# Routing descent two rounds a tile, bit search two bits a tile, and two causal beats moved

**Profiler page.** The page is one execution under the profiler, slowest core; times in us unless marked ns, Lnnn a source line. Parts: engine busy times, 40 slices in busy tenths (PEclk is TensorE's granted clock), DMA queues, the critical chain, the costliest instruction groups (busy, mean ns, idle before and its releaser), DMA issues. The chain is left out here.

```text
span 2560.7 us, 42698 instructions
## 1 busy us (share of the span) xinstructions
PE 2333.6 (91%) x14763; PEld 1288.5 (50%) x14763; DVE 1836.3 (72%) x5284; ACT 1464.0 (57%) x3272; POOL 640.8 (25%) x559
## 2 busy tenths in 40 slices
PE   5899999999989999999986999999999987999994
PEld 2344444544444444445443566666666654555552
DVE  4877788787878878887773567676767863477676
ACT  2365676666666667666573466666664223565552
POOL 4100222211212112031121122222212135345613
PEclk8899999999999999999998999999999998999998
DMA  7543544426344453434412000000000003333323
GB/s 131 104 76 48 105 81 80 80 51 109 74 78 79 65 102 75 67 71 73 93 35 73 18 9 10 16 9 17 9 17 9 1 11 102 91 84 89 89 59 91
DMA packets 138565, 159.17 MB, mean 62 GB/s; under 512 B 23218, under 2 KB 108637, under 8 KB 138256
## 3 DMA queue, kind: packets, MB, share of 16 engines
q1 hardware_dynamic: 129136, 141.66, 27.7%
q0 software_dynamic: 9216, 14.78, 3.1%
HBM read 105.18 MB, written 61.74 MB: 65 GB/s over the span
## 5 line engine op out<-in xcount | busy, mean ns | idle before, releaser
L655 ACT ACTIVATE pf<-psT 128x512 f32<-128x512 f32 (+3 forms) x1536 | 671.8, 496 | 388.7 <-PE psT L984 295.7
L751 DVE CUSTOM_DVE_ANT_0 psS<-psS,mask_qk 128x128 f32<-128x128 f32 (+3 forms) x1024 | 495.1, 499 | 206.7 <-PE psS L972 203.7
L972 PE MATMUL psS<-ks,qs 96*128 96x512 bf16 (+3 forms) x1536 | 507.2, 334 | 40.6 <-DVE m L751 22.1
L981 PE MATMUL psT<-qs,ks 99*128 99x512 bf16 (+3 forms) x1536 | 494.4, 330 | 12.6 <-ACT pf L655 11.1
L754 DVE TENSOR_REDUCE m<-psS 128x1 f32<-128x512 f32 x512 | 350.3, 684 | 44.4 <-PE psS L972 41.3
L953 PE MATMUL psO<-pf,vx 128*32 128x512 f32 (+3 forms) x3072 | 294.6, 502 | 0.0
L972 PEld LDWEIGHTS psS<-ks,qs 96*128 96x128 bf16 x1536 | 150.9, 98 | 273.2 <-issue 93.9
L1472 POOL TENSOR_TENSOR l_pn<-l_pr,l_rs 128x1024 f32<-128x1024 f32 x64 | 121.4, 1897 | 549.4 <-DVE l_rs L1684 549.4
L984 PE MATMUL psT<-mask_kq,ident_b 128*128 128x128 bf16 x1024 | 224.8, 222 | 0.0
L981 PEld LDWEIGHTS psT<-qs,ks 99*128 99x128 bf16 x1536 | 151.4, 99 | 121.4 <-ACT pf L655 74.3
L1441 POOL DMA_INDIRECT chosen_scratch<-h_xb,rowT x128 | 129.8, 1014 | 119.3 <-DVE h_xb L1859 73.7
(11 more groups left out here) (283 smaller groups left out, 4081.5 us busy)
## 6 DMA issues: line engine op xcount, KB each, us to landing
qs<-part_scratch SPq DMA_DIRECT2D x192, 128.0 KB, 6.2
ks<-part_scratch SPq DMA_DIRECT2D x192, 128.0 KB, 6.8
part_scratch<-qp SPq DMA_DIRECT2D x32, 384.0 KB, 2.6
part_scratch<-kp SPq DMA_DIRECT2D x32, 384.0 KB, 3.4
kv_mem<-in_L_attn_x_dram SPq DMA_DIRECT2D x8, 1024.0 KB, 12.7
xres<-in_L_attn_x_dram SPq DMA_DIRECT2D x8, 1024.0 KB, 15.6
x_scratch<-xn SPq DMA_DIRECT2D x32, 256.0 KB, 2.1
x_mem<-x_scratch SPq DMA_DIRECT2D x16, 512.0 KB, 3.9
```

What stands on the lines that cost most here:

```text
L655: act.activation(pf[:, m % RING, h, 0:w], psT[:, n % 3, 0:w], ACT.Exp, scale=SCALE).then_inc(ex, 1)
L751: v.tensor_tensor_reduce(out=psS[:, ns % 3, 0:w], in0=psS[:, ns % 3, 0:w], in1=mask_qk[:, 512 - w:512], scale=1.0, scalar=-3e38, op0=ALU.a ...
L972: pe.matmul(psS[:, ns % 3, 0:w], qs[g1][0:QK_ROWS, i, P * j:P * j + P], ks[g1][0:QK_ROWS, i, a:a + w], start=True, stop=True).then_inc(sc, 1)
L981: last = pe.matmul(psT[:, n % 3, 0:w], ks[hg][:, i, P * j:P * j + P], qs[hg][:, i, a:a + w], start=True, stop=not diag)
```

**Timings so far.**

| what | value |
| --- | --- |
| median of the timed runs | 2560.51 us |
| profiled execution, its own time | 2562.39 us |
| its span | 2560.7 us |
| TensorE matmul busy | 2333.6 us (91%) |
| VectorE busy | 1836.3 us (72%) |
| ScalarE busy | 1464.0 us (57%) |
| GpSimd busy | 640.8 us (25%) |
| granted TensorE clock, mean | 0.974 |

**Reference program.**

```python
x = layernorm(x + causal_attention(x))          # (8, 1024, 256), 16 heads of 16
def coor_descent(s, k):                         # 50 rounds, one after the other
    def body(_, ab):
        a, b = ab
        a = log(k) - logsumexp(s + b, axis=-1)
        b = -relu(s + a)
        return a, b
    a, b = fori_loop(0, 50, body, (0, -s))
    return exp(s + a + b)
def route(x, token, n):
    scores = coor_descent(x @ token, n * 9 / 8)
    return top_k(scores, n)                     # 256 queries, 512 keys of each batch
light = light_local_attn(x)                     # windows of 128, 8 heads of 64
heavy = heavy_attn(x[idx_q], x[idx_kv], scores_kv) * scores_q   # scattered to idx_q
x = layernorm(x + light + heavy)
```

**Change tried.** It has four parts. The tiles 0 to 11 make two rounds of the descent each (`round_bounds` on VectorE, `round_exps` and `round_log` on ScalarE, `round_sum` on TensorE), the tiles 12 to 36 one, and ScalarE's exponential of a tile's first round stands ahead of the exponentials of the attention. The search starts at tile 38 and tries two bits a tile (points 1 and 3) in fifteen tiles; the ranking, the scatters and the scaling of the routed weights, which hang on `RANK`, come four tiles earlier. In the causal stage ScalarE's sums of the token products stand three beats later, and VectorE's copies of them stand in the next batch's work. The fold of the local weights in the last batch stands at beat 70 in place of 60.

```diff
@@ -635 +635 @@
                         kt, half = divmod(k, 2)
                         need(act, at_ps, 4 * (b - 1) + k + 1)
                         act.activation(AOT[:, kt, 512 * half:512 * half + 512], bank_of("at", b, hg, k), ACT.Copy).then_inc(at_out, 1)
-                    if f["epi"] and n - 11 in Y_SLOT:
-
-                        k = Y_SLOT.index(n - 11)
+                    if f["epi"] and n - 14 in Y_SLOT:
+
+                        k = Y_SLOT.index(n - 14)
                         e = 4 * (b - 1) + k
                         need(act, s_prod, ROUTES * (e + 1) if b < B else ROUTES * 4 * (B - 1) + k + 1)
                         if k == 0:
@@ -739 +739 @@
                                     orec[:].unsqueeze(3).to_broadcast([P, 4, 4, HD]), ALU.mult).then_inc(o_out, 1)
 
                 for n in range(BEATS):
-                    if (b, hg, n) == (B - 1, 1, 60):
+                    if (b, hg, n) == (B - 1, 1, 70):
                         local_inputs.fold(v)
                         local_inputs.scales(v, 0)
                     if f["ahead" if n >= SHIFT else "main"]:
@@ -818 +818 @@
                         v.scalar_tensor_tensor(out=rest[:, k % 2, :], in0=bank_of("pj", b, hg, k), scalar=bqk[:, 2 * isk + hg:2 * isk + hg + 1],
                                                in1=src, op0=ALU.add, op1=ALU.subtract).then_inc(pj_rest, 1)
 
-                    for stage in (13, 5, 3, 2, 7, 9):
+                    if hg == 1 and n == 3 and 1 <= b < B:
+
+                        need(v, s_dot, 2 * ROUTES * 4 * b)
+                        for route in range(ROUTES):
+                            v.tensor_copy(scol[:, route, NT * (b - 1):NT * b], sr[:, route, :]).then_inc(s_out, 1)
+                    for stage in (14, 5, 3, 2, 7, 9):
                         if not f["epi"] or n - stage not in Y_SLOT:
                             continue
                         k = Y_SLOT.index(n - stage)
@@ -841 +846 @@
                             v.memset(carry[:], 0.0)
                             for tt in (2 * k, 2 * k + 1):
                                 v.bn_aggr(mv2[:, tt, :], stats2[:, tt, :]).then_inc(y_ag, 1)
-                        elif stage == 13:
-                            if k == NT // 2 - 1:
-                                need(v, s_dot, 2 * ROUTES * (e + 1) if b < B else 2 * ROUTES * 4 * (B - 1) + 2 * (k + 1))
-                                need(v, s_last, 2 * NT // 2 if b == B else 0)
-                                at = bass.ds(NT * (b - 1), NT) if mid else slice(NT * (b - 1), NT * b)
+                        elif stage == 14:
+                            if b == B and k == NT // 2 - 1:
+                                need(v, s_dot, 2 * ROUTES * 4 * (B - 1) + 2 * (k + 1))
+                                need(v, s_last, NT)
                                 for route in range(ROUTES):
-                                    v.tensor_copy(scol[:, route, at], sr[:, route, :]).then_inc(s_out, 1)
+                                    v.tensor_copy(scol[:, route, NT * (B - 1):NT * B], sr[:, route, :]).then_inc(s_out, 1)
                         elif stage == 9:
                             if b == B:
                                 need(v, y_done, 2 * e + 2)
@@ -1039 +1043 @@
 
 
 NB = 29
-SEARCH = ITERS
-POINTS = 4
-RANK = SEARCH + (NB + 1) // POINTS
+TWICE = 12
+SEARCH = ITERS - TWICE
+PLACES = (1, 3)
+RANK = SEARCH + (NB + 1) // len(PLACES)
 SCATTERS = {RANK + 3: range(0, 5), RANK + 4: range(5, 10), RANK + 5: range(10, 16)}
 
 
 def searched(n, point):
 
-    return POINTS * (n - SEARCH) + point
+    return len(PLACES) * (n - SEARCH) + PLACES.index(point) if point in PLACES else -1
+
+
+def rounds_of(n):
+
+    first = 2 * n if n < TWICE else n + TWICE
+    return [i for i in ((first, first + 1) if n < TWICE else (first,)) if i < ITERS - 1]
 
 
 ST = NQ // P
@@ -1292 +1303 @@
         o_ok = sem("h_o_ok")
         o_out = [sem(f"h_o_out{g}") for g in range(2)]
 
-        def descends(n):
-            return 0 <= n < ITERS - 1
-
         def row(h):
 
             return (h % 2) * (FH // 2) + h // 2
@@ -1525 +1533 @@
                 need(act, s_n, n)
                 act.activation(l_pr[:], sub[:], ACT.Exp, scale=LSCALE).then_inc(s_ex, 1)
 
+            def round_exps(i):
+                need(act, d_sb, 2 * i + 2)
+                act.activation(d.e[:], d.under[:, 0:P], ACT.Exp, bias=d.under[:, P:P + 1], scale=-1.0,
+                               accum_out=d.z[:]).then_inc(d_ex, 1)
+
+            def round_log(i):
+                act.wait_ge(d_sum, i + 1)
+                act.activation(d.lz[:], psZ, ACT.Ln).then_inc(d_ln, 1)
+
             squares(1)
             empty(0, PIECES[:10])
             exps(0)
@@ -1537 +1554 @@
                     act.wait_ge(t_ps, n + 1)
                     need(act, a_ps, n)
                     act.activation(l_pT[:, 4 * c:4 * c + 4, :], psP[:, 4 * c:4 * c + 4, :], ACT.Copy).then_inc(t_out, 1)
+                rounds = rounds_of(n)
+                if rounds:
+                    round_exps(rounds[0])
                 if more and p == 0:
                     empty(u + 1, first)
                 if n + 1 < WT:
                     exps(n + 1)
-                if descends(n):
-                    i = n + 1
-                    need(act, d_sb, 2 * i)
-                    act.activation(d.e[:], d.under[:, 0:P], ACT.Exp, bias=d.under[:, P:P + 1], scale=-1.0,
-                                   accum_out=d.z[:]).then_inc(d_ex, 1)
                 if n == SEARCH - 1:
                     act.wait_ge(v_cap, 1)
                     act.activation(scr[:], capped[:], ACT.Exp).then_inc(a_scr, 1)
                 if more and p > 0:
                     empty(u + 1, first)
+                if len(rounds) == 2:
+                    round_log(rounds[0])
                 if p == 0 and u + 2 < UNITS_L:
                     squares(u + 2)
                 if more:
                     empty(u + 1, second)
+                if len(rounds) == 2:
+                    round_exps(rounds[1])
+                if more:
                     empty(u + 1, third)
-                if descends(n):
-                    act.wait_ge(d_sum, n + 1)
-                    act.activation(d.lz[:], psZ, ACT.Ln).then_inc(d_ln, 1)
+                if rounds:
+                    round_log(rounds[-1])
 
         def routed_scalar(act):
             def take(b, u):
@@ -1683 +1702 @@
                 v.wait_ge(s_sum, 2 * n + 1)
                 v.reciprocal(l_rs[:, 1, :], l_rs[:, 0, :]).then_inc(s_sum, 1)
 
+            def round_bounds(i):
+                if i > 0:
+                    need(v, d_ln, i)
+                    v.tensor_scalar(d.na[:], d.lz[:], d.under[:, P:P + 1], d.logk[:, 0:1], ALU.subtract, ALU.subtract)\
+                     .then_inc(d_a, 1)
+                    need(v, d_a, i)
+                else:
+                    v.wait_ge(i_v, 5)
+                v.tensor_scalar(d.over[:], d.sx[:], d.na[:, 0:1], 0.0, ALU.subtract, ALU.max).then_inc(d_sb, 1)
+                need(v, d_sb, 2 * i + 1)
+                need(v, d_ex, i)
+                v.tensor_tensor(d.under[:], d.over[:], d.sx[:], ALU.subtract).then_inc(d_sb, 1)
+
             def try_bit(k):
                 v.tensor_scalar(cand[:], thr[:], 1 << (NB - k), None, ALU.bitwise_or).then_inc(v_cand, 1)
                 v.wait_ge(v_cand, k + 1)
@@ -1788 +1820 @@
                 settle(n, 0)
                 if more and p == 0:
                     empty(u + 1, first)
-                if descends(n):
-                    i = n + 1
-                    if n > 0:
-                        need(v, d_ln, i - 1)
-                        v.tensor_scalar(d.na[:], d.lz[:], d.under[:, P:P + 1], d.logk[:, 0:1], ALU.subtract, ALU.subtract)\
-                         .then_inc(d_a, 1)
-                        need(v, d_a, i - 1)
-                    if n == 0:
-                        v.wait_ge(i_v, 5)
-                    v.tensor_scalar(d.over[:], d.sx[:], d.na[:, 0:1], 0.0, ALU.subtract, ALU.max).then_inc(d_sb, 1)
-                    need(v, d_sb, 2 * i - 1)
-                    need(v, d_ex, i - 1)
-                    v.tensor_tensor(d.under[:], d.over[:], d.sx[:], ALU.subtract).then_inc(d_sb, 1)
-                if n == ITERS - 1:
-                    need(v, d_ln, n)
+                rounds = rounds_of(n)
+                if rounds:
+                    round_bounds(rounds[0])
+                if n == SEARCH - 1:
+                    need(v, d_ln, ITERS - 1)
                     v.tensor_scalar(d.na[:], d.lz[:], d.under[:, P:P + 1], d.logk[:, 0:1], ALU.subtract, ALU.subtract)\
                      .then_inc(d_a, 1)
-                    need(v, d_a, n)
+                    need(v, d_a, ITERS - 1)
                     v.tensor_scalar(capped[:], d.sx[:, 0:P], d.na[:, 0:1], 0.0, ALU.subtract, ALU.min).then_inc(v_cap, 1)
                 if n + 1 < WT:
                     differences(n + 1)
@@ -1823 +1845 @@
                     numbers_out()
```

(25 more changed lines are left out.)

**Estimate beforehand.** TensorE was taken to set the time in the local stage. Search and second rounds net 2 us, the tail 4 and the causal stage 4: 2560.5 - 2 - 4 - 4 = 2550.5 us, predicted as 2550, range 2538 to 2563.

**Effect.** New time over old: 1.0105, so slower.

The changed kernel takes 2588.16 us, median of four runs (2578.92 to 2588.57), beside 2558.48 us for the kernel before on the same chip: a ratio of 1.0105 with a 95% interval of 1.0085 to 1.0126. The medians are 29.7 us apart, and by the ratio the change costs about 27 us; every run after the change took longer than every run before it. The prediction was 2550 us with a range of 2538 to 2563.

What follows compares the result with a forecast made beforehand.

Steps and rivals of the forecast that it cites:

- The second round: Local stage, twelve tiles: an added sum and three VectorE operations cost 0.25 to 0.5 us a tile, 3 to 6 us together.
- strongest counter-case: Twelve tiles: VectorE's second bounds hold TensorE 1.5 us each, causal shift brings nothing; 2573 us; slower by over 0.5%: 0.07.
- The causal stage: Causal stage: three beats later, about half of ScalarE's 55.1 us wait goes; perhaps 0.5 us of TensorE a batch, 4 us.
- The search: Local search tiles: the old cost, some 11 us for 30 bits, becomes about 0.25 us a tile over fifteen tiles, 4 us.
- The tail: Last four local tiles: scatters and weight scaling leave, taking 4 us off; what follows is not shortened.

**Why the prediction was wrong.**

The kernel became slower because of two things that the prediction had priced too low or with the wrong sign, and a third that it did not have at all. Against a forecast of 10 us less, the span grew by 25.7 us. The largest part, 15.9 us, is the second round in each of the tiles 0 to 11, and 8.9 us of it are ScalarE's function table loads.

**The second round: forecast 3 to 6 us more, measured 15.9.** The prediction put a second round at its small sum on TensorE and three short operations on VectorE, 0.25 to 0.5 us a tile. It took 1.3 us a tile. This is the main cause, and the step that failed is that sum: it counted the work and left out what lies between a round's exponential and its logarithm. ScalarE loads a function table each time it goes from one to the other, 1.283 us a load, 98 of them in both kernels. They were visible before the change too, but with two loads a tile they lay beside TensorE's work. With four, the chain of waits from the transposed weights to the output product holds two of them (1.28 + 0.49 + 0.95 + 0.48 + 1.28 + 0.18 us on ScalarE alone), since the logarithm reads the bank that the output product writes. With both logarithms of these tiles replaced by copies, so that no load was left in them, the twelve tiles took 136.2 us in place of 145.1, with every wait kept. Replacing only the first gave 140.0. So 8.9 of the 15.9 us are shown to be the loads. The Trainium skill, page "ScalarE: Activation LUTs", section "Table sets: the hidden batching unit", says that tables are loaded as sets and that one set holds both the exponential and the logarithm, so that an exponential behind a logarithm needs no load of its own. The trace agrees that tables are loaded at a switch, but here each switch between the two has a load, 98 for 49 rounds; whether a shared set removes them was not tried.

**What is left of the second round.** With the loads out, a unit of four two-round tiles took 45.41 us against 43.08 us before the change. The prediction's strongest counter-case was that VectorE's second bounds hold TensorE. They are part of it: their first operation, `r_over`, took 1.24 to 1.90 us in place of 0.29 in each two-round tile, because it starts right behind the reciprocal that also releases GpSimd's 1.90 us division. They are not the main part: with the loads out `r_over` was held for its longest, 1.9 us, and the unit was still only 1.0 us above a one-round unit of the same kernel (44.42). Moving these bounds behind the addition of the output, where `r_over` took 0.29 us again, made the units 50.84 us in place of 48.68: a round is a serial loop from bounds to exponential to sum to logarithm, and bounds that start late are worse than bounds that are held. How the last 2.3 us a unit divide between the sum, the held bounds and the new order on ScalarE is not settled.

**The exponential in front: forecast nothing, measured 8.0 us.** The prediction did not price the new order at all. In the one-round tiles the round's exponential now stands ahead of ScalarE's other work. With the old order a unit of four such tiles took 43.02 us in place of 44.42. Most of the difference, 1.12 us, lies where a unit's first tile begins: there ScalarE's copy of the transposed rows, which TensorE's next projections need, stands behind a table load of 1.28 us and the round's exponential, and TensorE waits 1.28 us for it. With the old order the copy came ahead of the load and TensorE did not wait. Another 0.39 us lies in the tile ahead of it, where the exponential's 0.49 us delays the attention's exponentials. No run moved the exponential past the copy alone. In the two-round tiles the new order is worth 9.0 us, since TensorE's sum waits for that exponential ahead of its projections. The order was right for twelve tiles and wrong for the 25 that follow.

**The causal stage: forecast 4 us less, measured about 8 us more.** The prediction saw that ScalarE's wait for GpSimd's products (55.1 us) would shrink and that the single product buffer would keep some of it. It forecast half a microsecond of TensorE a batch from that. The wait did shrink, to 19.4 us. What failed is the step from there to a gain for TensorE. The buffer turned the wait round: GpSimd now waited 34.8 us for ScalarE, its products came later, and in seven batches they fell on two subtractions of VectorE, which took 1.13 and 1.30 us in place of 0.18 each, and TensorE waited for what VectorE does next. Over the seven places TensorE lost 14.4 us, in part because its clock was granted at half behind some of them; the rest of the stage gained some of that back. With the sums, the copies and the fold put back the loss at these places was gone, the first output product came 8.35 us earlier and the kernel took 2573.8 us in place of 2588.2. With the later beats kept and the products in three slots in place of two the loss was gone as well, the kernel took 2569.6 us, and that product came 13.7 us earlier than before the change. So the forecast gain may well be there, but not with the single buffer that the prediction left in place; one trace shows it, in a stage that varies by some microseconds. The Trainium skill, page "SBUF — State Buffer", section "Who interferes with whom", says that a VectorE instruction with two SBUF inputs contends with a GpSimd instruction that reads SBUF, and that the second to issue waits until the first has finished. The two subtractions are of that form and the trace agrees: 1.13 and 1.30 us beside products of 1.28 us each.

**The search: right in kind, somewhat too large.** Two bits a tile were to cost 0.25 us a tile, as they have half a tile for their round trip. A unit of four such tiles took 44.4 us, where four bits a tile took 49 and a unit without search 43.1, so it was 0.3 us a tile. From tile 36 to the last one the change gained 7.3 us, where the search (7) and the tail (4) were to bring 11 together; 1.6 us of that is the tail, which leaves 5.7 us for the search.

**The tail: right in kind, too large.** The scatters and the weights' scaling left the last tiles, but between the output products of tiles 60 and 63 only 1.6 us came back (26.17 to 24.57), not 4. The last two output products took 3.68 and 3.80 us as they had (3.80 and 3.63): the granted clock in them was 0.54 and 0.50, before it was 0.50 and 0.54. And as the prediction said, nothing behind the local stage became shorter (445.4 and 445.6 us).

Corrected with these numbers the sum is 8.8 (causal stage) + 15.9 (second rounds) + 8.0 (order in the one-round tiles) - 7.3 (search and tail) + 0.3 (behind them) = 25.7 us.

**What to carry to other kernels.**

When more rounds of a serial loop are folded into one tile, price the loop's latency and not its work, and look for function table loads between its steps: a pair that hides once in a tile may not hide twice. Before an instruction in a shared slot is moved later, ask which engine waits for the slot, and what that engine's late start will lie beside. Before an instruction is moved to the front of an engine, look at everything that it is moved past, copies that another engine waits for above all. An order that is right for tiles of one kind should be given to those tiles alone.

**What was not expected of the hardware.**

- A VectorE subtraction of 0.18 us over 32 columns took 1.13 to 1.31 us beside GpSimd's products of 1.28 us, and one of 0.29 us over 129 columns up to 1.90 us beside a division of 1.90 us. In the kernel before, the same subtraction took 2.89 us, from 1248.6 us on, beside a GpSimd addition of 4.51 us, and both ended at 1251.5 us. In these cases the cost went by what was left of GpSimd's instruction, not by VectorE's own size.
- The same causal code ended its last copies of the scores at 1395.0 to 1404.8 us in six profiled runs. Between 150 and 1390 us of them, without the long stretch at the stage's end, TensorE's clock was granted at half for 27 to 44 us in all. Differences of a few microseconds in that stage are not evidence by themselves; the same unit of the local stage, with the same local code, repeated to 0.02 us from trace to trace.
